# Two tiles of the first slab side by side, started ahead of the second half's first layer

**Profile.** The page is one execution under the profiler, slowest core; times in us unless marked ns, Lnnn a source line. Parts: engine busy times, 40 slices in busy tenths (PEclk is TensorE's granted clock), DMA queues, the critical chain, the costliest instruction groups (busy, mean ns, idle before and its releaser), DMA issues.

```text
span 241.4 us, 3877 instructions; the slowest of 8 cores (237.3 to 241.4 us)
## 1 busy us (share of the span) xinstructions
PE 234.6 (97%) x1016; PEld 179.5 (74%) x1016; DVE 184.1 (76%) x589; ACT 176.7 (73%) x611; POOL 164.4 (68%) x176
## 2 busy tenths in 40 slices
PE   7998899999999999999999999999999999999996
PEld 7755676677787777887788778877787778888885
DVE  0568886499669884989986976979696729698971
ACT  2339886497689758996699759985899579988622
POOL 5437377388895998698799775595829662968640
PEclk9999799999999999999999999999999999999999
DMA  5474059589792699658745688354506533455200
GB/s 93 98 171 154 7 96 251 117 186 262 128 289 44 125 237 278 178 109 205 196 91 94 142 186 238 64 110 77 97 7 119 104 68 58 87 105 111 45 3 0
DMA packets 13672, 30.36 MB, mean 126 GB/s; under 512 B 2273, under 2 KB 4354, under 8 KB 13650
## 3 DMA queue, kind: packets, MB, share of 16 engines
q0 software_dynamic: 5344, 16.26, 37.1%
q1 hardware_dynamic: 8306, 13.86, 18.5%
HBM read 13.59 MB, written 0.79 MB: 60 GB/s over the span
## 4 chain that ended last, share of the span: by engine, by line
PE 84%; DMA 6%; DVE 5%; ACT 2%; POOL 1%; issue 1%; SPq 0%; DVEq 0%
PE mix L986 24%; PE mix L987 23%; PE mix L988 23%; PE layer_ps L965 9%; DMA prod<-in_w 3%; DMA land<-in_table,idx 2%; DVE prod L804 2%; PE layer_ps L957 2%; POOL land L502 1%; PE layer_ps L937 1%; ACT prod L626 1%; DMA ids_sb<-in_ids_t 1%; PE mix L1030 1%; PE mix L1071 1%; DVE pairs L753 1%
## 5 line engine op out<-in xcount | busy, mean ns | idle before, releaser
L626 ACT ACTIVATE prod<-mix,x 128x128 f32<-128x128 f32 x420 | 116.4, 387 | 29.6 <-PE mix L988 28.4
L804 DVE SCALAR_TENSOR_TENSOR prod<-mix,x,prod 128x128 f32<-128x128 f32 x348 | 95.2, 343 | 27.5 <-ACT prod L626 19.7
L986 PE MATMUL mix<-w_hi,cur_hi 128*128 128x512 f32 x256 | 113.7, 444 | 1.9 <-DVE w_lo L705 1.9
L987 PE MATMUL mix<-w_lo,cur_hi 128*128 128x512 f32 x256 | 100.9, 394 | 0.0
L988 PE MATMUL mix<-w_hi,cur_lo 128*128 128x512 f32 x256 | 100.9, 394 | 0.0
L986 PEld LDWEIGHTS mix<-w_hi,cur_hi 128*128 128x128 f32 x256 | 48.4, 189 | 21.1 <-issue 6.1
L987 PEld LDWEIGHTS mix<-w_lo,cur_hi 128*128 128x128 f32 x256 | 48.4, 189 | 15.3 <-issue 6.7
L988 PEld LDWEIGHTS mix<-w_hi,cur_lo 128*128 128x128 f32 x256 | 48.5, 189 | 10.6
L543 POOL DMA_DIRECT2D prod<-prod x30 | 27.9, 929 | 35.0 <-DVE prod L804 29.5
L552 POOL TENSOR_TENSOR part<-prod 128x512 f32<-128x512 f32 x30 | 48.3, 1609 | 3.3 <-DMA prod<-prod 3.3
L626 ACT ACTIVATE prod<-mix,x_twice 128x128 f32<-128x128 f32 x144 | 40.1, 395 | 11.6 <-PE mix L988 10.9
(11 more groups left out here) (80 smaller groups left out, 128.6 us busy)
## 6 DMA issues: line engine op xcount, KB each, us to landing
prod<-prod POOLq DMA_DIRECT2D x30, 512.0 KB, 5.1
window<-fields_scratch SPq DMA_DIRECT2D x24, 256.0 KB, 5.4
prod<-in_w SPq DMA_DIRECT2D x4, 512.0 KB, 6.2
base<-fields_scratch SPq DMA_DIRECT2D x6, 256.0 KB, 4.9
top<-in_top SPq DMA_DIRECT2D x2, 512.0 KB, 7.6
fields_scratch<-land SPq DMA_DIRECT2D x12, 64.0 KB
base_last<-fields_scratch SPq DMA_DIRECT2D x9, 64.0 KB, 3.2
window_last<-fields_scratch SPq DMA_DIRECT2D x9, 64.0 KB, 3.1
```

The costliest lines, as they stand in the source:

```text
L626: op = nc.scalar.activation(prod[:, tile % PROD_TILES, i, cols], mix[(n * STEPS + s) % MIX_BANKS][:, cols], ACT.Copy, scale=scale_of(n, j, h))
L804: nc.vector.scalar_tensor_tensor(so_far, mix[(n * STEPS + s) % MIX_BANKS][:, cols], scale_of(n, j, h), so_far, ALU.mult, ALU.add).then_inc ...
L986: nc.tensor.matmul(bank[:], hi, w1_hi[:, cols], start=True, stop=False)
L987: nc.tensor.matmul(bank[:], hi, w1_lo[:, cols], start=False, stop=False)
```

**Timings so far.**

| | us |
|---|---|
| device time, median of 3 (lowest, highest) | 243.19 (242.92, 246.18) |
| span of the profiled execution, slowest core (core 6) | 241.4 |
| spans of the other seven cores | 237.3 to 239.6 |
| busy in the span: TensorE, VectorE, ScalarE, GpSimd | 234.6, 184.1, 176.7, 164.4 |
| one four-part multiply-add step on VectorE (L804), at about 30 us | 1.12 |
| two splits of the second filter (L705) | 1.30 |
| one column product of 128x512 (L742) | 0.68 |

**Reference program.**

```python
x0 = e                                    # (1024, 32, 32): gathered embedding rows, b h d
for W in (filter_0, filter_1):            # to 128 units, then 128 units
    z = einsum('bhd,bmd->bhmd', x0, prev) # outer product of fields, for each of 32 dims
    cur = relu(einsum('bpd,pn->bnd', z.reshape(b, h * m, d), W[0]))
    prev = cur; outs.append(cur)
z = concatenate(outs, axis=1).sum(-1)     # (1024, 256)
h = relu(concatenate([z, dense_ctx], 1) @ W_top1 + b_top1)
y = relu(h @ W_top2 + b_top2) @ W_top3
```

**Modification.** The first two tiles of slab 0 are taken alternately, the filter columns in the outer loop: step 0 is tile 0 with columns 0, step 1 tile 1 with columns 0, step 2 tile 0 with columns 1, and so on for 16 steps. Two of these steps are issued between half 1's transposes and half 1's layer 1. The rounding and splitting of the second filter are spread over the steps. Roles within the two tiles are changed (the tile with five A steps is now tile 1 and not tile 0), banks begin at number 4, and half 1's split of the layer-1 output (`split_first(1)`) follows step 5. All counts that semaphores wait for go by the new order.

```diff
-FIRST_ROLES = ["ADADAADA", "ADADADAD", "ADADADAD", "ADADAADA"]
+FIRST_ROLES = ["ADADADAD", "AADADADA", "ADADADAD", "ADADAADA"]
...
+def taken_in_order():
+
+    side_by_side = [(tile, k) for k in range(TILE_STEPS) for tile in range(TILES // 2)]
+    return side_by_side + [(tile, k) for tile in range(TILES // 2, ALL_TILES) for k in range(TILE_STEPS)]
+
+
+ORDER = taken_in_order()
...
-W1_HIGH = [0, 2, 4, 6]
-W1_HIGH_AT = {0: 6, 2: 7}
-W1_LOW = [2, 4, 6]
-W1_LOW_AT = {1: [6], 3: [7]}
+EARLY_STEPS = 2
+FIRST_SPLIT_AT = 5
+FIRST_BANK = 4
+W1_HIGH_AT = {1: [2, 3], 3: [4], 4: [5], 7: [6, 7]}
+W1_LOW_AT = {1: [2, 3], 5: [4, 5], 9: [6, 7]}
...
+        def bank_of(step):
+
+            return mix[(step + FIRST_BANK) % MIX_BANKS]
...
-            rounded = 0
             for half in range(HALVES):
-                for k in range(rounded, W1_HIGH[half]):
-                    round_w1(k)
-                rounded = W1_HIGH[half]
                 if half > 0:
+                    for k in range(EARLY_STEPS):
+                        round_w1(k)
                     finish_first(half - 1)
...
-            for k in range(rounded, W1_HIGH[HALVES]):
-                round_w1(k)
-            finish_first(HALVES - 1)
-            for k in range(W1_HIGH[HALVES], W1_HIGH[HALVES + 1]):
-                round_w1(k)
             for n in range(SLABS):
                 for s in range(STEPS):
-                    if s % TILE_STEPS in a_steps(n * TILES + s // TILE_STEPS):
+                    tile, k = ORDER[n * STEPS + s]
+                    if k in a_steps(tile):
                         multiply(n, s)
-                    if n * STEPS + s in W1_HIGH_AT:
-                        round_w1(W1_HIGH_AT[s])
+                    for late in W1_HIGH_AT.get(n * STEPS + s, []):
+                        round_w1(late)
+                    if n * STEPS + s == EARLY_STEPS - 1:
+                        finish_first(HALVES - 1)
...
             copy_half(0)
+            low_w1(0)
             turn_half(1)
-            for k in range(W1_LOW[0]):
-                low_w1(k)
+            split_first(0)
             copy_half(1)
-            split_first(0)
-            for k in range(W1_LOW[0], W1_LOW[1]):
-                low_w1(k)
-            split_first(1)
-            for k in range(W1_LOW[1], W1_LOW[2]):
-                low_w1(k)
+            low_w1(1)
             for n in range(SLABS):
                 for s in range(STEPS):
+                    taken, taken_k = ORDER[n * STEPS + s]
                     j, k = divmod(s, TILE_STEPS)
                     tile = n * TILES + j
-                    if k in d_steps(tile):
+                    if taken_k in d_steps(taken):
                         multiply_add(n, s)
+                    if n * STEPS + s == FIRST_SPLIT_AT:
+                        split_first(1)
                     for late in W1_LOW_AT.get(n * STEPS + s, []):
                         low_w1(late)
...
-                if n == 0 and j == 0:
+                if tile == 0:
                     pe.wait_ge(w1_low, k + 1)
+                if 0 < step < EARLY_STEPS:
+                    wait_copied(0, 1, step - 1)
...
                 if half == 0:
                     pe.wait_ge(w0_ready, 2)
+                else:
+                    for s in range(EARLY_STEPS):
+                        layer2(0, s)
                 for t in range(CHUNKS):
                     first_layer1(half, t)
             for n in range(SLABS):
-                for s in range(STEPS):
+                for s in range(EARLY_STEPS if n == 0 else 0, STEPS):
```

More of the change, by code:

```diff
@@ L75, in d_steps, with prods_with, macs_with, all_prods @@
     return [k for k, r in enumerate(roles(tile)) if r == "D"]
[L78 to L85, removed]
+def taken_in_order():
+    side_by_side = [(tile, k) for k in range(TILE_STEPS) for tile in range(TILES // 2)]
+    return side_by_side + [(tile, k) for tile in range(TILES // 2, ALL_TILES) for k in range(TILE_STEPS)]
+ORDER = taken_in_order()
+SCALAR_ORDER = [(tile, k) for tile, k in ORDER if roles(tile)[k] == "A"]
+VECTOR_ORDER = [(tile, k) for tile, k in ORDER if roles(tile)[k] == "D"]
+def prods_with(tile, i):
+    return SCALAR_ORDER.index((tile, a_steps(tile)[i])) + 1
+def macs_with(tile, i):
+    return (VECTOR_ORDER.index((tile, d_steps(tile)[i])) + 1) * GROUP
+def all_prods(tile):
+    return prods_with(tile, -1)
+def all_macs(tile):
+    return macs_with(tile, -1)
 def additions(tile):
@@ L242, in bank_taken @@
 def bank_taken(step):
-    tile, k = divmod(step, TILE_STEPS)
+    tile, k = ORDER[step]
     if k in a_steps(tile):
-        return "A", prods_before(tile) + a_steps(tile).index(k) + 1
-    return "D", macs_before(tile) + (d_steps(tile).index(k) + 1) * GROUP
+        return "A", prods_with(tile, a_steps(tile).index(k))
+    return "D", macs_with(tile, d_steps(tile).index(k))
 def build_program(nc, dense_t, ids_t, table, folds_in, tails_in, last_folds_in, w1_in, small_in,
@@ L384, in by_row @@
             return ap.rearrange("p (b j d) -> p b j d", j=TILES, d=TILE_DIM)
+        def bank_of(step):
+            return mix[(step + FIRST_BANK) % MIX_BANKS]
         def mlp_bank(c):
-            return mix[(SLABS * STEPS + c) % MIX_BANKS]
+            return bank_of(SLABS * STEPS + c)
         def half_cols(half):
@@ L516, in add_product @@
                 if i + 2 < products:
-                    pool.wait_ge(prods_done, prods_before(tile) + i + 3)
+                    pool.wait_ge(prods_done, prods_with(tile, i + 2))
                     nc.gpsimd.tensor_tensor(total, mine[1] if i == 0 else total, mine[i + 2],
@@ L520, in add_product @@
                 else:
-                    pool.wait_ge(macs_done, macs_before(tile + 1))
+                    pool.wait_ge(macs_done, all_macs(tile))
                     nc.gpsimd.tensor_tensor(total, total, mine[0], ALU.add).then_inc(sums_done, 1)
@@ L540, in add_slots @@
                 half = HALF_SLOTS * GROUP * UNITS
-                pool.wait_ge(prods_done, prods_before(tile) + 2 * HALF_SLOTS)
-                pool.wait_ge(macs_done, macs_before(tile + 1))
+                pool.wait_ge(prods_done, prods_with(tile, 2 * HALF_SLOTS - 1))
+                pool.wait_ge(macs_done, all_macs(tile))
                 nc.gpsimd.dma_start(slots[:, 0:half], slots[:, half:], accum_op=ALU.add
@@ L553, in add_rest @@
                 for i, more in enumerate(mine[2 * HALF_SLOTS:]):
-                    pool.wait_ge(prods_done, prods_before(tile) + 2 * HALF_SLOTS + i + 1)
+                    pool.wait_ge(prods_done, prods_with(tile, 2 * HALF_SLOTS + i))
                     pool.wait_ge(sums_done, sums_before(tile) + i + 1)
@@ L564, in add_up_last @@
                 pool.wait_ge(folds_done, 2 * (LAST_TILE - 2) + 1)
-                pool.wait_ge(prods_done, prods_before(LAST_TILE) + 3)
+                pool.wait_ge(prods_done, prods_with(LAST_TILE, 2))
                 mine = [prod[:, LAST_TILE % PROD_TILES, a, :] for a in range(1, 3)]
@@ L612, in multiply @@
             def multiply(n, s):
-                j, k = divmod(s, TILE_STEPS)
-                tile = n * TILES + j
+                tile, k = ORDER[n * STEPS + s]
+                j = tile % TILES
                 i = a_steps(tile).index(k)
@@ L626, in multiply @@
                     op = nc.scalar.activation(prod[:, tile % PROD_TILES, i, cols],
-                                              mix[(n * STEPS + s) % MIX_BANKS][:, cols],
+                                              bank_of(n * STEPS + s)[:, cols],
                                               ACT.Copy, scale=scale_of(n, j, h))
@@ L795, in multiply_add @@
                 if i == 0:
-                    dve.wait_ge(prods_done, prods_before(tile) + 1)
+                    dve.wait_ge(prods_done, prods_with(tile, 0))
                 dve.wait_ge(mix_done, n * STEPS + s + 1)
@@ L802, in multiply_add @@
                     if i > 0:
-                        dve.wait_ge(macs_done, macs_before(tile) + (i - 1) * GROUP + u + 1)
-                    nc.vector.scalar_tensor_tensor(so_far, mix[(n * STEPS + s) % MIX_BANKS][:, cols],
+                        dve.wait_ge(macs_done, macs_with(tile, i - 1) - GROUP + u + 1)
+                    nc.vector.scalar_tensor_tensor(so_far, bank_of(n * STEPS + s)[:, cols],
                                                    scale_of(n, j, h), so_far,
@@ L982, in layer2 @@
                     pe.wait_ge(prods_done if who == "A" else macs_done, count)
-                bank = mix[step % MIX_BANKS]
+                bank = bank_of(step)
                 hi, lo = cur1_hi[:, n % 2, j * P:(j + 1) * P], cur1_lo[:, n % 2, j * P:(j + 1) * P]
@@ L1041, in sum_last_tile @@
                 total, last = layer1_ps[:, 0:UNITS], len(a_steps(LAST_TILE)) - 1
-                pe.wait_ge(prods_done, prods_before(ALL_TILES))
+                pe.wait_ge(prods_done, all_prods(LAST_TILE))
                 for i in (last, 0):
@@ L1045, in sum_last_tile @@
                         if i == 0:
```

(6 more changed lines are left out.)

**Predicted.** The prediction took TensorE to set the end, with VectorE close behind at the start. A ceiling of 2.5 us less about 1.5 us of new waits left 1 us to win: 242.1 us, range 240.5 to 243.7 us.

**Outcome.** Slower: a run takes 0.87% more time than it did.

| | us |
|---|---|
| kernel before, median of 20 | 243.83 |
| changed kernel, median of 20 | 245.51 |
| ratio, with its 95% interval | 1.0087 (1.007 to 1.0104) |
| span of the profiled execution, slowest core (core 3); the other cores | 243.9; 240.8 to 242.7 |
| busy in it: TensorE, VectorE, ScalarE, GpSimd | 236.4, 184.7, 176.5, 163.2 |

The change makes the kernel 0.9 per cent slower, 2.1 us by the ratio. The 242.1 us of the prediction and its range up to 243.7 us are missed, and so is the direction.

A forecast was written before the change was run, and what follows sets the result against it.

The forecast's parts named there:

- TensorE, once under way, runs almost without a break: Whole kernel after the start: TensorE sets the end, so an early microsecond it saves should survive to the end.
- The ceiling of 2.5 us at the start: Start: TensorE's waits of 0.6 us for a VectorE copy and 1.9 us for second-filter low parts vanish, 1 per cent.
- The new waits behind VectorE: Fifth and seventh filter columns, third or fourth transpose: TensorE waits anew for VectorE, taking back about 1.5 us.
- VectorE come 1 us sooner: From the later splits to slab 1's last column product: work unchanged, so VectorE can come perhaps 1 us sooner.
- The clock: Profiled core, 24 to 30 us: the fall to 0.72 may vanish if the new gaps are shorter, else stays.
- The strongest way to the other side: Start: splits queue behind multiply-adds, TensorE waits longer, the clock falls again, and the kernel takes 244.5 us.

**Why the prediction was wrong.**

**The main cause: a collision 35 us behind the change.** The prediction held that TensorE, once under way, runs almost without a break, so that what is won early survives. That step failed at one place, between the 49th and the 65th step of layer 2. Taking two tiles side by side moved GpSimd's additions against VectorE's products: one addition came to start 2.0 us ahead of TensorE's 57th step on all cores, where it had been 3.1 us on five cores and 2.4 to 2.7 on three. VectorE's product of two SBUF tensors (a product of pairs for slab 3), still issued 1.64 us ahead of that step, fell on it and lasted 1.91 us instead of 0.84. VectorE's next results came later, TensorE waited for a PSUM bank that they read (0.51 us ahead of the 58th step), and the stretch took 12.9 to 13.0 us on all cores instead of 11.9 on most. With that product two steps later the stretch took 11.7 us and the kernel 242.06 us beside 241.79 of the kernel before (ratio 1.0011); the changed kernel has the ratio 1.0087, and a near copy of it with the collision (filter columns 2 and 3 split ahead of the products), on the same chip, 1.0074. With VectorE left as it was, and GpSimd's addition started sooner by one gather, the product took 0.68 us and the kernel 242.2 beside 242.02 us (ratio 1.004). The product moved by two steps in the kernel before won nothing: undisturbed cores, those of all timed executions whose mean granted clock was at least 0.999, took 237.4 against 237.3 us (medians).

The Trainium skill has this on its page "SBUF — State Buffer", in the section "Who interferes with whom": a VectorE instruction with two inputs in SBUF contends with a GpSimd instruction that reads SBUF, and the one that issues second is blocked until the first is done. The trace agrees: addition from 67.92 to 69.62 us, product issued at 68.28 and over at 70.19, 0.57 us behind the addition, where such a product alone takes 0.68. Where the addition ended 0.09 us behind the product's issue, it took 0.68 us too.

Behind that place the step held. From the 81st to the 256th step of layer 2 all eight cores of the kernel before took 136.14 us, and so did every core of the other kernels whose clock stayed full there.

In device time the collision is most of the loss: with the product moved the ratio is 1.0011, with the collision 1.0074. On undisturbed cores it is the smaller part: of the 3.0 us by which they are slower in the near copy (240.6 against 237.6 us) the moved product gives back 1.3 us, and the other 1.7 us come of the start, below.

**The ceiling of 2.5 us at the start.** The prediction's first term was the 0.6 and 1.9 us for which TensorE waits. They were read rightly, on core 6. But that is the slowest core: up to the 18th step TensorE waited 2.4 and 2.6 us on two cores of the kernel before, and only 1.0 to 1.6 us on the other six (waits over 0.15 us, from 14 us on). So most cores had about 1.5 us to win. And to fill waits is not to win them. In medians of the eight cores, layer 2 began 3.2 us sooner, but with half 1's layer 1 behind its first two steps the third stood only 0.8 us ahead; the lead was 1.4 us at the ninth step, nothing at the 13th, and at the 18th TensorE was 0.6 us behind.

**The new waits behind VectorE.** This is the term that failed first. Foreseen were waits at the fifth and seventh filter column and at the third or fourth transpose, about 1.5 us in all, because VectorE is close behind. The places were right in the main: 0.86 to 1.76 us at the fifth column on all cores, 0.72 to 0.79 us at the seventh on five, and on the other three 0.64 to 0.80 us ahead of a transpose, the fourth on the slowest core and the second on two. The size was not: the waits came to 1.9 to 2.6 us up to the 18th step, so that they took more than the old ones on six of the eight cores. The prediction had VectorE come 1 us sooner, and it came later. In 15 to 21 us it was busy 2.5 to 3.2 us instead of 3.4 to 4.7: the first two steps give it nothing, ScalarE rounds columns 2 and 3 behind two products, and half 1's layer 1 is later by two steps. VectorE is full after that and never makes up for it. On four cores it also stood idle for 0.7 to 1.5 us in front of an addition whose input was still coming by DMA, and there the wait at the fifth column was 1.0 to 1.8 us in place of 0.86 (the prediction did not have this wait). The 18th step started at 33.9 us instead of 33.3 (medians of the eight cores of each profile), and another 0.3 us went between it and the 49th (30.67 us in place of 30.35).

Splitting columns 2 and 3 first did not mend it (18th step at 33.9 to 34.6 us); splitting columns 2 to 5 first did so by half there (33.6 against 34.2 us), and in the time by only 0.2 us (239.1 against 239.3 on undisturbed cores, over two chips). With that, the product moved and the two steps behind half 1's layer 1 again, the kernel as a whole was as fast as before (ratio 0.9999), its undisturbed cores still 0.7 us slower (238.6 against 237.9). The two steps ahead with the tiles in order were slow without any collision (1.0062), their undisturbed cores 239.5 against 237.6 us. So standing ahead costs by itself, and so does the order side by side. How they share the 1.7 us (239.3 against 237.6) is not settled: the order with the early splits takes about 0.7, standing ahead 0.5 to 1.9 by what it is compared with, and the kernels with two things changed need not add up.

**The clock.** The prediction allowed for the early fall of the clock to vanish. In the changed kernel's profile the slowest core still has it (0.72 of the clock in 24 to 30 us); in the variants it mostly went. With the product moved, 1 of 80 core spans had a fallen clock, against 25 of 184 in the kernel before beside it. That hides part of the loss, since the time is that of the slowest core: undisturbed cores lose 1.7 us, and yet the slowest core's median span is 240.1 against 239.8 us. The fall to 0.81 around 88 to 108 us, new in the changed kernel's profile, is not the cause: 0.7 per cent is lost without it, and on another chip the kernel before has it too. It is not free either: from the 81st to the 256th step the cores of that profile took 136.7 to 138.2 us in place of 136.14. How often it struck the 20 runs of the kernel before is not on record, so its share in the 1.0087 stays open; the near copy, whose clock stayed full, has 1.0074.

**The strongest way to the other side** was put as splits that queue behind multiply-adds, more waiting and a falling clock, 244.5 us. Its first half happened. The collision was in no sentence. Of the 3.4 us between 242.1 and 245.51 about 0.6 are the kernel before, which took 243.83 us in 20 runs and 243.19 in the three known at the start.

**What to carry to other kernels.**

When a change moves one engine against another, look at every place downstream where VectorE reads two tensors from SBUF while GpSimd does the same, not only at the place of the change; the place is found by comparing step by step when each step of TensorE starts, and mended by moving one instruction. Group means don't show it: pair products took 924 ns on average on the slowest core of the changed kernel (875 to 985 ns over its cores) and 1013 ns (881 to 1013) in the one with GpSimd's addition sooner, which was 1.2 us faster on undisturbed cores (239.4 against 240.6). Most pair products fall on some work of GpSimd in every kernel here; only a long one that TensorE's next bank hangs on costs time. And before work is pulled ahead on the engine that has the longest chain, ask which engine is full next: here VectorE's idle time before 21 us came back as later transposes: with VectorE busy 0.7 us more in 15 to 21 us, the 18th step started 0.6 us sooner (medians).

**What the runs showed of the hardware.**

VectorE's product of two SBUF tensors beside an addition of GpSimd does not slow down in proportion: it ends 0.56 to 0.57 us behind the addition, whether it was issued 0.36 or 1.43 us into it. Over all ten profiles 923 products of pairs were issued while GpSimd ran an elementwise instruction, and 914 of them ended 0.55 to 0.68 us behind the end of it, from whatever point of it they were issued; beside no work of GpSimd one takes 0.67 to 0.69 us. Core 2 of the kernel before shows a case in between, addition and product:

```profile
67.42 1.72 POOL L552 TENSOR_TENSOR part<-prod 128x512 f32<-128x512 f32 x1
...
68.17 1.53 DVE L753 TENSOR_TENSOR pairs<-window,base 128x512 f32<-128x512 f32 x1
```

The granted clock can fall with TensorE busy all the time, and it does so for pairs of cores together (mean of 0.971 on cores 0 and 1 and 0.969 on cores 2 and 3 in the profile below) and by the chip. These are windows of cores 0 and 4 of the kernel before with the pair product later, on a chip where the kernel before showed the same:

```profile
core 0: us, PE busy (x), PEclk, DMA share, GB/s
88.00:108.00 20.00, 20.00 (x85) 0.94 0.79 197
108.00:140.00 32.00, 32.00 (x125) 0.93 0.64 139
...
core 4: us, PE busy (x), PEclk, DMA share, GB/s
88.00:108.00 20.00, 20.00 (x87) 1.00 0.73 180
108.00:140.00 32.00, 32.00 (x131) 1.00 0.67 143
```

In the changed kernel's profile the matmuls of core 0 follow each other at 0.26 us around 94 us, between the 0.23 us at full clock (2.4 GHz) and the 0.43 us of the early fall of core 6 of the kernel before, so the window's 0.81 is neither of the two levels held throughout. What sets off this later fall stays open; it wasn't tried.
